# Layer 1's first rotation pair multiplied out of PSUM, and the group branch's output products moved behind the projections

## The chip, the cores and the metric

One Trainium2 chip, all 8 cores. Each core computes its own piece of the output and nothing is exchanged between cores. The metric is the device time of the slowest core, in microseconds (us). The kernel before took a median of 181.4 us in three runs (181.18 to 181.54).

## The reference, cut to what matters

Two branches work on the same normalised input and are added to it at the end. The *group branch* is grouped attention with 8-wide heads, a window of 32 and a feed-forward with GELU. The *layer branch* is two layers of local attention with 8 heads of 64 and a window of 64, each followed by a gated feed-forward. The change is in the second of these layers (layer 1), in the part that makes queries and keys:

```python
q, k, v = jnp.split(shift_token(x) @ wqkv, 3, axis=-1)
q = l2norm(q) * q_scale            # k likewise, with k_scale
q = q * cos * scale + rotate_half(q) * sin * scale
k = k * cos / scale + rotate_half(k) * sin / scale
```

and where the group branch's last product is added in: `x + gelu(h2 @ Wf1 + bf1) @ Wf2 + bf2`.

## The kernel before, in words

A core holds 640 tokens, features on the 128 partitions and tokens along the free axis, in two chunks: chunk 0 has tokens 0 to 383 (from 64 on where layer 1 is concerned, so 320 wide), chunk 1 the last 256. The kernel is written as one hand-ordered instruction stream for each engine, with semaphores between them.

**Projections.** For each layer and chunk there are eight products of 128 features (`query_key`, k = 0 to 7; four of keys, then four of queries, by `qk_tile`). TensorE writes them into a ring of four PSUM banks (`RING`, `product`, `bank_free`). For each product ScalarE (`raw_tile`) makes a scaled copy into the SBUF buffer `both` (line 1098) and then the squares into `sq` (line 1102); the second frees the bank. The squares are summed over each head by TensorE (`sum_squares`, line 552), floored by VectorE (`floor_sums`, line 1590), turned (`turn_sums`) and made into inverse norms by ScalarE (`guess_norms`) and VectorE (`norms`).

**Rotation.** Products go in pairs. When both copies of a pair are there, SyncE issues two DMAs (line 426) that write the copy with even and odd partitions exchanged into the other half of the pair's place in `both`. There are four such places, so the copy of pair p waits until pair p-4 has been rotated (semaphore `turned`). VectorE then multiplies copy and exchanged copy by the two rotary tables in one instruction (`times_tables`, line 1362) and later adds the halves into `qk` (`rotated`, line 1373), which counts up `turned`. A layer has eight pairs: q = 0 to 3 in chunk 0, q = 4 to 7 in chunk 1. VectorE's loop over q runs `times_tables(q)` and then `rotated(q-1)`.

**Around the change.** At the end of layer 0 TensorE makes the last feed-forward tiles, then two projections of layer 1 ahead of time (`AHEAD` = 2, the products k = 0 and 1 of chunk 0), then the feed-forward's output of chunk 1. VectorE finishes the gated tile `gated(1, 2)` (line 1694), adds that output (`mlp_sum(1)`, line 1704) and shifts the tokens (`shift`). ScalarE loads an activation table and copies and squares the two early products. In layer 1 TensorE's order is projections k = 2, 3, then `a_output(0)` (line 880, the last product of the group branch for chunk 0), k = 4, 5, `sum_squares`, k = 6, 7, `a_output(1)`, and then the eight projections of chunk 1. VectorE adds each `a_output` (`group_output`, line 1572) after `rotated(0)` and `rotated(2)`. TensorE waits for both additions (semaphore `a_added`) before the value products `values(0)` to `values(4)`. After them come the turning of the norms (`turn_norms`, line 916), their spreading over partitions (`spread_norms`, line 926), VectorE's `scale` (line 1626), and the window attention.

Of the kernel before, what the change touches and what calls it, by code (L numbers as in the profile page):

```python
# [61 lines left out]

AHEAD = 2

STAGES = [("a_proj", 8)]
for _l in range(LAYERS):
    STAGES += [(f"qk{_l}0", B_QK if _l == 0 else B_QK - AHEAD)]
# [34 lines left out]
def qk_tile(k):  # L102

    return (k + 4) % B_QK


def values_use(l, t):
# [48 lines left out]
def bc(l, c, k):  # L156

    return from_place(c, 0 if l == 0 and k < 4 else Q0)
# [35 lines left out]
def program(nc, x, first, group, turns, fold, late, wb, tabs, cbf, out):  # L194
    ctx = ExitStack()
    with ctx:
# [3 lines left out]
        def sem(name):  # L200
            return ctx.enter_context(nc.semaphore(name))
# [22 lines left out]
        def doubled(mask, windows, repeat):  # L224
# [83 lines left out]
        tok_norm, row_norm = sem("tokens_normed_twice"), sem("tokens_normed")  # L308
        mm_full = sem("product_ready")
        drained = [sem(f"bank{b}_drained") for b in range(RING)]  # L310
        raw_rdy, prod_rdy, sum_rdy, turned = (sem(n) for n in (
            "raw_copied", "rotary_products", "group_sums_rotated", "rows_rotated"))
        a_centred = sem("group_sum_centred")
# [53 lines left out]
        def rows_pair(l, c, k):  # L367

            return (l * CHUNKS + c) * B_QK // 2 + k // 2

        def side_n(l, c, k):
            return (l * CHUNKS + c) * 4 + k

        def on(l, t):

            return l * TILES + t
# [28 lines left out]
        with nc.Block() as block:  # L405

            @block.sync
            def _(sp):
                for c, tt in enumerate(CHUNK_TILES):
                    sp.dma_start(x_tok[:, tt[0]:tt[-1] + 1, :], x[:, tt[0]:tt[-1] + 1, :]).then_inc(x_in[c], 16)  # L410
                sp.dma_start(group_s[:, :], group).then_inc(group_in, 16)
                sp.wait_ge(group_in, 16)
                for dst, src, signal in (
                        (cbf_s[:, :], cbf, mask_in), (wb_s[:, 0, :], wb[:, 0, :], wb0_in),
                        (tab_s[:, 0:4, :], tabs, tab_b_in), (fold_s[:, :], fold, fold_in),
                        (late_s[:, :], late, late_in), (wb_s[:, 1, :], wb[:, 1, :], wb1_in)):
                    sp.dma_start(dst, src).then_inc(signal, 16)


                for two in range(LAYERS * CHUNKS * B_QK // 2):  # L420
                    jb, slot = 2 * two, 2 * two % RAWS
                    l, c, k = jb // (CHUNKS * B_QK), jb // B_QK % CHUNKS, jb % B_QK
                    w = width(bc(l, c, k))
                    sp.wait_ge(raw_rdy, jb + 2)
                    for r in range(2):
                        sp.dma_start(both[r::2, slot // 2, 1, :, 0:w], both[1 - r::2, slot // 2, 0, :, 0:w])\
                          .then_inc(rot_rdy[slot // 2], 16)
                    if c == CHUNKS - 1 and k == B_QK - 2:
                        if l:
                            sp.wait_ge(win_heads, on(l, 0))  # L430
                        for cc, tt in enumerate(CHUNK_TILES):
                            t0, t1 = tt[0], tt[-1] + 1
                            for t in tt:
                                taken(sp, values_use(l, t))
                            u0, u1 = max(t0, 1), min(t1, TILES - 1)
                            sp.dma_start(vS[64:128, u0:t1, :], vB[0:64, u0:t1, :]).then_inc(v_shifted[cc], 16)
                            sp.dma_start(vS[0:64, t0 + 1:u1 + 1, :], vB[64:128, t0:u1, :]).then_inc(v_shifted[cc], 16)
                for c, tt in enumerate(CHUNK_TILES):
                    sp.wait_ge(out_rdy, c + 1)
                    t0, t1 = max(tt[0], 1), tt[-1] + 1  # L440
                    if c == 0:
                        sp.dma_start(out[0:P - START, :], x_tok[START:P, 0, :]).then_inc(out_done, 16)
                    sp.dma_start(out[t0 * P - START:t1 * P - START, :].rearrange("(t p) d -> p t d", p=P),
                                 x_tok[:, t0:t1, :]).then_inc(out_done, 16)
                sp.wait_ge(out_done, 16 * (CHUNKS + 1))
# [59 lines left out]
            def _(pe):  # L505
# [368 lines left out]
                def a_output(c):  # L874
                    w = width(gc(c))
                    pe.wait_ge(a_hidden_gelu, c + 1)
                    if c == 0:
                        pe.wait_ge(hidden_gelu, 5)
                    for f in range(A_FF):
                        mm = pe.matmul(head_bank[c][:, 0:w], wf2_s[:, f, :], a_hid[:, f, gc(c)], start=(f == 0), stop=(f == 3))  # L880
                    mm.then_inc(a_summed, 1)
# [29 lines left out]
                for l in range(LAYERS):  # L911
# [20 lines left out]
                    if l:  # L932
                        pe.wait_ge(shift_rdy, l * 4 + 1)
                        for k in range(AHEAD, B_QK):
                            query_key(l, 0, k)
                            if k == 3:
                                a_output(0)
                            if k == B_QK - 1:
                                a_output(1)
                            if k == 5:  # L940
                                sum_squares(l, 0, 0)
                        pe.wait_ge(shift_rdy, l * 4 + 2)
                    for k in range(B_QK):
                        if l or k >= 2:
                            query_key(l, 1, k)
                        if l and k == 0:
                            sum_squares(l, 0, 1)
                        if k == 4:
                            turn_sums(l, 0)
                        if l == 0 and k < ROPE_TILES:  # L950
                            keep_warm(ROPE_WARM, bank[:, 5, 0:CH])
# [119 lines left out]
            def _(act):  # L1071
# [19 lines left out]
                def raw_tile(l, c, k):  # L1091

                    i, jb, w = qk_use(l, c, k), pair(l, c, k) - 4, width(bc(l, c, k))
                    act.wait_ge(mm_full, i + 1)
                    if jb >= RAWS:
                        act.wait_ge(turned, (jb - RAWS) // 2 + 1)
                    g = V_L + l * VL_N + VL_QS + qk_tile(k) // 4
                    act.activation(both[:, jb % RAWS // 2, 0, jb % 2, 0:w], bank[:, i % RING, 0:w], ACT.Identity,  # L1098
                                   scale=vec_s[:, g:g + 1]).then_inc(raw_rdy, 1)
                    if jb >= SQUARES:  # L1100
                        act.wait_ge(ss_done, (jb - SQUARES) // 4 + 1)
                    act.activation(sq[:, jb % SQUARES, 0:w], bank[:, i % RING, 0:w], ACT.Square).then_inc(drained[i % RING], 1)  # L1102
# [234 lines left out]
            def _(dve):  # L1337
# [8 lines left out]
                def group_rotate(c, k):  # L1346
# [3 lines left out]
                    for n, b in enumerate((V_BQ, V_BQR) if k else (V_BK, V_BKR)):  # L1350
                        dve.wait_ge(mm_full, i + n + 1)
                        dve.scalar_tensor_tensor(both[:, c, n, k, 0:w], bank[:, (i + n) % RING, 0:w], vec_s[:, b:b + 1],
                                                 tab_s[:, 4 + n, s], ALU.add, ALU.mult).then_inc(drained[(i + n) % RING], 1)

                def times_tables(l, q):

                    c, k = q * 2 // B_QK, q * 2 % B_QK
                    n, s, r = rows_pair(l, c, k), bc(l, c, k), 2 if k < 4 else 0
                    w = width(s)
                    z = both[:, n % (RAWS // 2), :, :, 0:w]  # L1360
                    dve.wait_ge(rot_rdy[n % (RAWS // 2)], 32 * (n // (RAWS // 2) + 1))
                    dve.tensor_tensor(z, z, tab_s[:, r:r + 2, s].unsqueeze(2).to_broadcast([P, 2, 2, w]),  # L1362
                                      ALU.mult).then_inc(prod_rdy, 1)

                def rotated(l, q):

                    c, k = q * 2 // B_QK, q * 2 % B_QK
                    n, s = rows_pair(l, c, k), bc(l, c, k)
                    t, w = qk_tile(k), width(s)
                    if l and q == 0:  # L1370
                        dve.wait_ge(win_scored, on(l, 0))
                    dve.wait_ge(prod_rdy, n + 1)
                    dve.tensor_tensor(qk[:, t:t + 2, s], both[:, n % (RAWS // 2), 0, :, 0:w],  # L1373
                                      both[:, n % (RAWS // 2), 1, :, 0:w], ALU.add).then_inc(turned, 1)

# [208 lines left out]
                for l in range(LAYERS):  # L1584
# [47 lines left out]
                        for n in steps_:  # L1632
                            norms(c, n)

                    for q in range(B_QK):
                        times_tables(l, q)
                        if l == 0 and q == 0:
                            even(2)
# [5 lines left out]
                            norm_steps(0, (3, 4))  # L1644
                        elif q == 7:
                            norm_steps(0, (6,))
                        if q:
                            rotated(l, q - 1)
                        if q == 5:
                            norm_steps(0, (2,))  # L1650
# [4 lines left out]
                            group_biases()  # L1655
                        if q == 1 + l:
                            floor_sums(0)
                        if l and q in (1, 3):
                            group_output(q // 2)
                    norm_steps(1, (0, 1, 2))  # L1660
                    rotated(l, B_QK - 1)
                    norm_steps(1, range(3, NORM_STEPS))
# [57 lines left out]
                    if l == 0:  # L1720
                        mlp_sum(0)
                    gated(1, 2)
                    if l:
                        dve.wait_ge(branches_met, CHUNKS)
                        mlp_sum(0)
# [167 lines left out]
```

## Time and profile before

| | before |
|---|---|
| median of 3 runs | 181.4 us (181.18 to 181.54) |
| the profiled execution | 180.48 us |
| its span on the slowest core | 178.7 us (177.1 to 178.7 over the 8 cores) |
| TensorE busy | 159.6 us, 89% |
| VectorE busy | 125.1 us, 70% |
| ScalarE busy | 113.8 us, 64% |
| granted TensorE clock | 1.00 on all cores |

The busy shares are averages over many stages. In the span's 40 slices TensorE is at eight or nine tenths nearly throughout, while VectorE is full in some stages and half idle in others, so that which engine decides differs from stage to stage. The stage that the change touches runs from 105 to 137 us. DMAs are idle there but for the exchanges, the program's own instructions, and at its end the shifting of the values.

### The profile page before, as it was taken

Reading aid. Unit: us, or ns where it says so; the run is one execution under the profiler, and the core shown is the slowest. Engines: PE = TensorE matmul, PEld = TensorE weight load, DVE = VectorE, ACT = ScalarE, POOL = GpSimd, SP = SyncE. Lnnn points to the kernel's source line nnn. Section 1 sums busy time; section 2 is a strip of 40 time slices with the busy share of each in tenths; the row PEclk is TensorE's granted clock in tenths of the full one; section 3 lists DMA queues with packets and bytes.
Section 4 is the critical chain, followed back from the end, with each engine's and each line's share of the span. In section 5 each row is a group of like instructions: output and inputs, shape, how many; then the busy total and the mean of one; then the engine's idle time right before and its main releaser. Section 6 shows DMA issues by size and latency. Waiting matters only on the chain.

```text
span 178.7 us, 4125 instructions; the slowest of 8 cores (177.1 to 178.7 us)
## 1 busy us (share of the span) xinstructions
PE 159.6 (89%) x1593; PEld 106.5 (60%) x1593; DVE 125.1 (70%) x272; ACT 113.8 (64%) x310; POOL 20.4 (11%) x32
## 2 busy tenths in 40 slices
PE   0599989999989999999899989988889988798992
PEld 0368667665555446567896658654224756686781
DVE  1847797437999958999626562879997899553353
ACT  2614766996585636989645688646551899945830
POOL 6024592000000000023100000000000022200000
PEclk9999999999999999999999999999999999999999
DMA  6499980025223071000000002332344000000002
GB/s 140 114 264 322 318 286 6 6 96 205 86 72 105 0 192 47 4 0 4 2 4 0 2 0 73 130 107 104 117 119 116 4 2 4 0 6 0 0 4 59
DMA packets 7039, 13.92 MB, mean 78 GB/s; under 512 B 848, under 2 KB 5332, under 8 KB 6636
## 3 DMA queue, kind: packets, MB, share of 16 engines
q1 hardware_dynamic: 6840, 13.50, 24.8%
q8 instruction: 13, 0.21, 0.5%
q10 hardware_dynamic: 180, 0.15, 0.3%
q14 instruction: 6, 0.05, 0.1%
HBM read 6.44 MB, written 0.26 MB: 38 GB/s over the span
## 4 chain that ended last, share of the span: by engine, by line
PE 51%; DVE 28%; ACT 9%; DMA 6%; issue 4%; SPq 1%; POOL 1%; ACTq 0%; DVEq 0%
PE bank L516 13%; DVE both L1362 6%; PE bank L1006 6%; PE bank L859 5%; DMA both<-both 4%; DVE qk L1373 4%; DVE negb L1453 3%; PE bank L804 3%; PE bank L763 3%; PE bank L780 3%; PE bank L510 2%; ACT a_prob L1172 2%; PE bank L634 2%; ACT both L1098 2%; DMA x_tok<-x 2%
## 5 line engine op out<-in xcount | busy, mean ns | idle before, releaser
L1362 DVE TENSOR_TENSOR both<-both,tab_s 128x1024 f32<-128x1024 f32 (+2 forms) x16 | 22.2, 1387 | 6.3 <-DMA both<-both 6.3
L1172 ACT ACTIVATE a_prob<-bank,negb,inv_norm 128x128 f32<-128x128 f32 x40 | 17.9, 471 | 8.3 <-DVE negb L1450 7.2
L1098 ACT ACTIVATE both<-bank,first_s 128x256 f32<-128x256 f32 (+2 forms) x32 | 16.4, 513 | 8.6 <-PE bank L516 4.4
L516 PE MATMUL bank<-hT,wb_s 128*128 128x256 f32 (+2 forms) x64 | 19.9, 426 | 1.1 <-DVE hT L1514 0.7
L502 POOL TENSOR_TENSOR a_prob<-a_prob,recb 128x512 f32<-128x512 f32 x6 | 6.2, 1039 | 120.0 <-DVE recb L1482 120.0
L516 PEld LDWEIGHTS bank<-hT,wb_s 128*128 128x128 f32 x64 | 11.0, 189 | 6.4 <-issue 1.7
L1102 ACT ACTIVATE sq<-bank 128x256 f32<-128x256 f32 (+2 forms) x32 | 13.5, 422 | 0.0
L780 PE MATMUL bank<-first_s,a_prob 128*128 128x128 f32 x72 | 11.2, 283 | 1.8 <-DVE a_prob L1470 1.2
L1179 ACT ACTIVATE a_prob<-bank,negb,inv_norm 128x128 f32<-128x128 f32 x32 | 12.8, 495 | 0.0
L1373 DVE TENSOR_TENSOR qk<-both 128x512 f32<-128x512 f32 (+2 forms) x16 | 12.3, 768 | 0.0
L1006 PE MATMUL bank<-hT,w_g 128*128 128x256 f32 (+5 forms) x48 | 12.1, 394 | 0.0
L510 PE MATMUL bank<-idle_s 128*128 128x512 bf16 (+2 forms) x41 | 11.2, 356 | 0.0
L763 PE MATMUL bank<-qk 64*64 64x128 f32 x288 | 11.0, 275 | 0.0
L763 PEld LDWEIGHTS bank<-qk 64*64 64x64 f32 x288 | 8.6, 132 | 3.9 <-issue 3.9
L516 PE MATMUL bank<-wb_s,hT 128*128 128x512 f32 x20 | 10.5, 624 | 0.0
L1453 DVE TENSOR_REDUCE negb<-bank 128x8 f32<-128x1024 f32 x8 | 9.7, 1218 | 1.0 <-PE bank L763 1.0
L1274 ACT ACTIVATE vB<-bank 128x512 f32<-128x512 f32 x10 | 5.9, 592 | 6.9 <-PE bank L516 6.8
L1006 PEld LDWEIGHTS bank<-hT,w_g 128*128 128x128 f32 (+1 forms) x48 | 8.5, 178 | 2.8 <-DVE hT L1502 0.3
L780 PEld LDWEIGHTS bank<-first_s,a_prob 128*128 128x128 f32 x72 | 7.7, 140 | 3.9 <-DVE a_prob L1470 1.9
L1694 DVE SCALAR_TENSOR_TENSOR oT<-bank,bias,sq 128x256 f32<-128x256 f32 (+5 forms) x12 | 5.8, 499 | 5.8 <-ACT sq L1314 5.7
L859 PE MATMUL bank<-oT,late_s 128*128 128x128 f32 (+2 forms) x64 | 9.2, 286 | 0.6 <-ACT oT L1198 0.6
L1198 ACT ACTIVATE oT<-bank 128x512 f32<-128x512 f32 (+1 forms) x10 | 5.9, 588 | 5.5 <-PE bank L804 5.5
(179 smaller groups left out, 341.3 us busy)
## 6 DMA issues: line engine op xcount, KB each, us to landing
both<-both SPq DMA_DIRECT2D x16, 128.0 KB, 2.1
both<-both SPq DMA_DIRECT2D x12, 160.0 KB, 2.2
wb_s<-wb SPq DMA_DIRECT2D x2, 768.0 KB, 12.7
tab_s<-tabs SPq DMA_DIRECT2D x1, 1280.0 KB, 10.4
late_s<-late SPq DMA_DIRECT2D x1, 1152.0 KB, 17.1
fold_s<-fold SPq DMA_DIRECT2D x1, 1098.0 KB, 14.3
vS<-vB SPq DMA_DIRECT2D x4, 256.0 KB, 3.1
both<-both SPq DMA_DIRECT2D x4, 192.0 KB, 2.8
```

The costliest lines, as they stand in the source:

```text
L510: pe.matmul(free, idle_s[:, 0:P], idle_s[:, 0:free.shape[1]], start=True, stop=True, skip_group_check=True)
L516: mm = pe.matmul(bank[0:m, i % RING, 0:n], lhs, rhs, start=(q == 0), stop=(q == len(parts) - 1))
L763: mm = pe.matmul(o, qk[r, h, q0:q0 + 64], qk[r, 4 + h, q0 - B_WIN:q0 + 64], start=False, stop=(h == 3), skip_group_check=True)
L780: mm = pe.transpose(turn_bank[g][:, h * P:(h + 1) * P], prob[:, t % 2, g, h, :], ident_s[:, :])
L859: mm = pe.matmul(dst[:, a - s.start:z - s.start], wob_s[:, l, f, :], oT[:, f, a:z], start=(f == 0), stop=(f == 3), skip_group_check=True)
L1006: pe.matmul(bank[0:w, hidden_place(l, c, f, part), 0:width(fc(l, c))], w1_g[:, l, o:o + w], hT[:, fc(l, c)], start=True, stop=True).then_i ...
L1098: act.activation(both[:, jb % RAWS // 2, 0, jb % 2, 0:w], bank[:, i % RING, 0:w], ACT.Identity, scale=vec_s[:, g:g + 1]).then_inc(raw_rdy, 1)
L1102: act.activation(sq[:, jb % SQUARES, 0:w], bank[:, i % RING, 0:w], ACT.Square).then_inc(drained[i % RING], 1)
L1172: ins = act.activation(prob[:, t % 2, 0, h, :], s_bank[t % 2][:, 0, h * P:(h + 1) * P], ACT.Exp, bias=negb[:, t % 2, 0, h:h + 1], scale=scale,
L1362: dve.tensor_tensor(z, z, tab_s[:, r:r + 2, s].unsqueeze(2).to_broadcast([P, 2, 2, w]), ALU.mult).then_inc(prod_rdy, 1)
L1373: dve.tensor_tensor(qk[:, t:t + 2, s], both[:, n % (RAWS // 2), 0, :, 0:w], both[:, n % (RAWS // 2), 1, :, 0:w], ALU.add).then_inc(turned, 1)
L1453: link(dve.tensor_reduce(b_, s_bank[t % 2].rearrange("p g (h k) -> p g h k", h=4), AX_X, ALU.max, negate=True))
```

## The change

Three edits go together.

1. The first pair of layer 1 (k = 0 and 1 of chunk 0, the early products) gets no scaled copy by ScalarE and no `times_tables`. Instead VectorE multiplies each product, straight out of PSUM, by its scale and by both tables in one instruction (`bank_products`), behind `gated(1, 2)` and ahead of `mlp_sum(1)`. ScalarE only squares the two products, after `bank_products`.
2. The exchange of this pair takes the second product (value times sine table) instead of the raw copy, and puts it into a free part of `vB`. `rotated` subtracts it from the first product. The loop of layer 1 then starts with `rotated(0)` and goes on with pair 1.
3. `a_output(0)` goes from behind k = 3 to behind k = 7 of chunk 0, and `a_output(1)` from behind k = 7 to behind k = 3 of chunk 1. VectorE's two `group_output`s go from q = 1 and 3 to q = 3 and 5.

```diff
+def product_first(l, c, k):
+    return l == 1 and c == 0 and k < PRODUCTS            # PRODUCTS = 2
+def raw_n(l, c, k):
+    return (l * CHUNKS + c) * B_QK + k - l * PRODUCTS
...
+        def swapped(k, w):
+            q = k // 2
+            return vB[:, :, :].rearrange("p t e -> p (t e)")[:, q * 2 * CH:(q + 1) * 2 * CH].rearrange("p (j w) -> p j w", j=2)[:, :, 0:w]
...  SyncE
-                    sp.wait_ge(raw_rdy, jb + 2)
+                    if product_first(l, c, k):
+                        sp.wait_ge(half_products, k + 2)
+                        sp.wait_ge(win_heads, on(l, 0))
+                        dst, src = swapped(k, w), both[:, slot // 2, 1, :, 0:w]
+                    else:
+                        sp.wait_ge(raw_rdy, raw_n(l, c, k) + 2)
+                        dst, src = both[:, slot // 2, 1, :, 0:w], both[:, slot // 2, 0, :, 0:w]
                     for r in range(2):
+                        sp.dma_start(dst[r::2], src[1 - r::2]).then_inc(rot_rdy[slot // 2], 16)
...  TensorE, layer 1
-                            if k == 3:
+                            if k == B_QK - 1:
                                 a_output(0)
-                            if k == B_QK - 1:
-                                a_output(1)
...  (the loop over k of chunk 1)
+                        if l and k == 3:
+                            a_output(1)
...  ScalarE, raw_tile
+                    if product_first(l, c, k):
+                        act.wait_ge(half_products, k + 1)
+                    else:
...                        (the wait for turned and the scaled copy, as before)
...  VectorE
+                def bank_products(l, k):
+                    i, s, m = qk_use(l, 0, k), bc(l, 0, k), rows_pair(l, 0, k)
+                    w, g = width(s), V_L + l * VL_N + VL_QS + qk_tile(k) // 4
+                    dve.wait_ge(mm_full, i + 1)
+                    dve.wait_ge(turned, m - RAWS // 2 + 1)
+                    dve.scalar_tensor_tensor(both[:, m % (RAWS // 2), :, k % 2, 0:w],
+                                             bank[:, i % RING, 0:w].unsqueeze(1).to_broadcast([P, 2, w]),
+                                             vec_s[:, g:g + 1], tab_s[:, 2:4, s], ALU.mult, ALU.mult).then_inc(half_products, 1)
...  rotated
+                    if product_first(l, c, k):
+                        dve.wait_ge(rot_rdy[n % (RAWS // 2)], 32 * (n // (RAWS // 2) + 1))
+                        dve.tensor_tensor(qk[:, t:t + 2, s], both[:, n % (RAWS // 2), 0, :, 0:w], swapped(k, w),
+                                          ALU.subtract).then_inc(turned, 1)
+                        return
...  the loop
-                    for q in range(B_QK):
+                    if l:
+                        for k in range(AHEAD, PRODUCTS):
+                            bank_products(l, k)
+                        for q in range(PRODUCTS // 2):
+                            rotated(l, q)
+                    first = l * PRODUCTS // 2
+                    for q in range(first, B_QK):
...
-                        if q:
+                        if q > first:
                             rotated(l, q - 1)
...
-                        if l and q in (1, 3):
-                            group_output(q // 2)
+                        if l and q in (3, 5):
+                            group_output(q // 2 - 1)
...  the end of layer 0
                     gated(1, 2)
+                    if l == 0:
+                        bank_products(1, 0)
+                        bank_products(1, 1)
```

## Rows read from the trace of the kernel before

**Rows 1.** All cores: span and mean granted clock.
```profile
core 1: 178.7 us, clock 1.000
core 3: 178.1 us, clock 1.000
```
**Rows 2.** Chain that ended last, 104 to 142 us: start, duration, what.
```profile
110.41 1.75 PE bank L880 x8
...
113.48 0.54 ACT both L1098
...
114.03 0.59 SPq L426
...
114.67 3.30 DMA both<-both
...
133.36 0.19 DVE rsp L1616
```
**Rows 3.** VectorE in order of time: start, duration, form, idle before.
```profile
106.66 0.48 DVE L1694 SCALAR_TENSOR_TENSOR oT<-bank,bias,sq 85x256 f32<-85x256 f32 x1
109.36 0.48 DVE L1704 SCALAR_TENSOR_TENSOR xT<-bank,first_s,xT 128x256 f32<-128x256 f32 x1 [2.22 <-PE bank L516]
...
112.03 1.49 DVE L1362 TENSOR_TENSOR both<-both,tab_s 128x1280 f32<-128x1280 f32 x1 [1.56 <-DMA both<-both]
114.04 1.49 DVE L1362 TENSOR_TENSOR both<-both,tab_s 128x1280 f32<-128x1280 f32 x1 [0.51 <-DMA both<-both]
115.45 0.82 DVE L1373 TENSOR_TENSOR qk<-both 128x640 f32<-128x640 f32 x1
116.18 0.48 DVE L1572 SCALAR_TENSOR_TENSOR aT<-bank,first_s,aT 128x260 f32<-128x260 f32 x1
117.99 1.49 DVE L1362 TENSOR_TENSOR both<-both,tab_s 128x1280 f32<-128x1280 f32 x1 [1.33 <-DMA both<-both]
...
120.61 1.48 DVE L1362 TENSOR_TENSOR both<-both,tab_s 128x1280 f32<-128x1280 f32 x1
...
127.29 1.23 DVE L1362 TENSOR_TENSOR both<-both,tab_s 128x1024 f32<-128x1024 f32 x1
```
**Rows 4.** ScalarE in order of time, same columns.
```profile
106.54 1.28 ACT L1332 ACT_TABLE_LOAD   x1
...
109.90 0.53 ACT L1098 ACTIVATE both<-bank,first_s 128x320 f32<-128x320 f32 x1 [0.47 <-PE bank L516]
110.33 0.43 ACT L1102 ACTIVATE sq<-bank 128x320 f32<-128x320 f32 x1
110.65 0.53 ACT L1098 ACTIVATE both<-bank,first_s 128x320 f32<-128x320 f32 x1
...
112.73 0.53 ACT L1098 ACTIVATE both<-bank,first_s 128x320 f32<-128x320 f32 x1 [1.23 <-PE bank L516]
```
**Rows 5.** TensorE in order of time, same columns.
```profile
106.69 1.34 PE L516 MATMUL bank<-hT,wb_s 128*128 128x320 f32 x4 [0.67 <-DVE hT L1514]
...
109.16 1.24 PE L516 MATMUL bank<-hT,wb_s 128*128 128x320 f32 x4
110.24 1.92 PE L880 MATMUL bank<-apart_s,late_s 128*128 128x260 f32 x8
...
127.17 2.84 PE L516 MATMUL bank<-wb_s,hT 128*128 128x512 f32 x6
```
**Rows 6.** Core 3, VectorE in order of time.
```profile
114.94 1.49 DVE L1362 TENSOR_TENSOR both<-both,tab_s 128x1280 f32<-128x1280 f32 x1 [2.13 <-DMA both<-both]
```
**Rows 7.** DMA queues, core 1, 115 to 115.5 us: packets, MB, share of 16 engines.
```profile
q8 instruction: 1, 0.02, 11.4%
```
**Rows 8.** The exchange's issues (L426), whole span.
```profile
DMA to landing us min/median/max: 2.1/2.1/3.3
```
**Rows 9.** VectorE's groups by form, whole span: busy, mean ns, idle before.
```profile
L1352 DVE SCALAR_TENSOR_TENSOR both<-bank,first_s,tab_s 128x352 f32<-128x352 f32 x4 | 2.3, 584 | 2.8 <-PE bank L516 2.8
```
**Rows 10.** Busy time in a stretch: PE, PEld, DVE, ACT, POOL, clock, DMA, GB/s.
```profile
122.00:126.00 4.00, 2.97 (x19) 1.18 (x17) 4.00 (x6) 2.67 (x9) 0.00 (x0) 1.00 0.24 84
```

More of the change, by code:

```diff
@@ L63 @@
 AHEAD = 2
+PRODUCTS = 2
 STAGES = [("a_proj", 8)]
@@ L310, in program @@
         drained = [sem(f"bank{b}_drained") for b in range(RING)]
+        half_products = sem("bank_times_tables")
         raw_rdy, prod_rdy, sum_rdy, turned = (sem(n) for n in (
@@ L423, in _ @@
                     w = width(bc(l, c, k))
-                    sp.wait_ge(raw_rdy, jb + 2)
+                    if product_first(l, c, k):
[5 more added lines that the diff above has]
+                        dst, src = both[:, slot // 2, 1, :, 0:w], both[:, slot // 2, 0, :, 0:w]
                     for r in range(2):
-                        sp.dma_start(both[r::2, slot // 2, 1, :, 0:w], both[1 - r::2, slot // 2, 0, :, 0:w])\
-                          .then_inc(rot_rdy[slot // 2], 16)
+                        sp.dma_start(dst[r::2], src[1 - r::2]).then_inc(rot_rdy[slot // 2], 16)
                     if c == CHUNKS - 1 and k == B_QK - 2:
@@ L1094, in raw_tile @@
                     act.wait_ge(mm_full, i + 1)
[L1095 to L1099, printed above, removed]
+                    if product_first(l, c, k):
+                        act.wait_ge(half_products, k + 1)
+                    else:
+                        if jb >= RAWS:
+                            act.wait_ge(turned, (jb - RAWS) // 2 + 1)
+                        g = V_L + l * VL_N + VL_QS + qk_tile(k) // 4
+                        act.activation(both[:, jb % RAWS // 2, 0, jb % 2, 0:w], bank[:, i % RING, 0:w], ACT.Identity,
+                                       scale=vec_s[:, g:g + 1]).then_inc(raw_rdy, 1)
                     if jb >= SQUARES:
@@ L1371, in rotated @@
                         dve.wait_ge(win_scored, on(l, 0))
-                    dve.wait_ge(prod_rdy, n + 1)
+                    if product_first(l, c, k):
[3 more added lines that the diff above has]
+                        return
+                    dve.wait_ge(prod_rdy, n + 1 - l * PRODUCTS // 2)
                     dve.tensor_tensor(qk[:, t:t + 2, s], both[:, n % (RAWS // 2), 0, :, 0:w],
```

## The prediction

> **What bounds the kernel now.** First the clock and spans of the cores: every core is at the full one of TensorE's two levels (2.4 GHz), the slowest is core 1 [rows 1]. Its profiled execution took 180.48 us, 0.92 under the median of 181.4; I work out a difference from this trace and take it off the median. Then the chain that ended last, from 104 to 142 us [rows 2]. The reader sees it run through TensorE's projections and `a_output(0)` (1.75 us), ScalarE's copy of a projection, SyncE's issue, an exchange of 3.30 us, and from 118 us until 133.5 only VectorE. So in layer 1's rotation VectorE is the bound once the third pair has come, and before that the exchanges are. VectorE in order of time says how much it idles before that [rows 3]: 1.56 us for pair 0, 0.51 for pair 1, 1.33 for pair 2, in all 3.40 us; from 117.99 on there is no gap. ScalarE and TensorE in order of time show why pair 2 is late: ScalarE waited 1.23 us for product k = 4 [rows 4], and TensorE made `a_output(0)` before it, 1.76 us from 110.24 to k = 4 at 112.00 [rows 5].
>
> **Part 1, the products out of PSUM.** It removes one `times_tables` of 1.49 us, 1.41 from start to start [rows 3], from VectorE's work behind 110.5 us, and two scaled copies of 0.53 us from ScalarE [rows 4]. It adds two instructions with 640 results each. The trace has none like it, so bounds: not under 0.82 us (a plain addition of 640 from SBUF [rows 3]), not over 1.49 (1280 results). The nearest row is the same kind with a PSUM operand, 0.584 us for 352 [rows 9]; with 0.48 for 256 [rows 3] the slope is about 1.05 ns, and 0.584 + 288 x 1.05 ns = 0.89 us. I take 0.89, or 1.7 for both back to back. Where do they lie? The two early products begin at 106.69, about 0.6 us each [rows 5], VectorE is free at 107.14, and then it idled 2.22 us for the feed-forward's output at 109.36 [rows 3]. So they run from 107.4 to 109.1 and fit into that idle time, with 0.2 to spare. Cost: nothing. If the cover is gone, everything on VectorE behind it is late by the excess, and ScalarE too: its squares wait for them (now done at 109.6), and it is due at 109.90 for k = 2 [rows 4], a margin of 0.3.
>
> The exchange of pair 0 can start when the second instruction has ended, 109.1. Before, it started when the copies were done: the second began 0.75 us after 107.84, the table load's end [rows 4] (the step between two tiles is 0.75: 109.90 to 110.65), so it ended at 109.1 as well. The exchange moves as many bytes and lands at 112.0 as before. VectorE then only subtracts (0.82) and idles from 112.85 to 114.04, as pair 1 lands when it did: k = 2 and 3 stand behind the feed-forward's output on TensorE, which doesn't move. So the 1.41 us taken away turn into waiting at first. SyncE has the same number of issues; its new wait for the window heads is over long before.
>
> **Part 2, the order on TensorE.** With `a_output(0)` behind k = 7, products k = 4 and 5 follow k = 3 at once (110.24 and 110.78, 0.54 each by the step of rows 5). Their banks are free: k = 4 needs the square of k = 1 (109.6), k = 5 the output added at 109.84. Now ScalarE paces: copies at 109.90, 110.65, then 111.40 and 112.15, the last ending at 112.68. Before, the second copy of pair 2 began at 113.48 [rows 2] and ended at 114.01. The pair is 1.33 us earlier. SyncE finished issuing pair 1 at 112.4 and is free. From copy to multiplication took 117.99 - 114.01 = 3.98 us; with that, pair 2 is multiplied at 112.68 + 3.98 = 116.66. VectorE has ended pair 1 at 115.45 and waits for it.
>
> A point on this 3.98. The landing took 3.30 us where the median of the exchanges is 2.1 [rows 8], and a packet of the program's own instructions ran on one DMA engine just then, 11.4% of 16 engines in half a microsecond, or 0.91 us [rows 7]. On core 3 it is pair 1 that was late: VectorE waited 2.13 us there [rows 6] against 0.51. So each core loses 1.2 to 1.6 us to such a fetch, at one pair or the other. The fetch hangs on TensorE's place in its program, and the number of instructions ahead of that place is nearly the same after the change, as is their time. I leave the delay in the sum. The Trainium skill's "Runtime: NRT & Kernel Launch", section "Instruction fetch mechanics", has blocks of 16 KiB fetched while the engine goes on, at a cost that is mostly hidden. The trace agrees for TensorE itself, but not for the exchanges that share the DMA engines. By that rule alone pair 2 would land about 1.1 us sooner, and the result would be the large gain below.
>
> **Part 3, the group outputs on VectorE.** Two instructions of 0.48 us, 0.40 from start to start [rows 3], move back two rounds each. At the fourth `times_tables` (120.61 [rows 3]) one of them was done and now is not. It starts at 119.28, 1.33 earlier, but with that 0.40 still owed: 0.93 net. At the seventh (127.29) both are done in both kernels, and the gain is 0.93: 126.36. Do the later exchanges keep up? Pair 3's copies end near 114.2, pair 4's near 117.4, each with more than 2.9 us to its use, and the copies that wait for a place in `both` wait for VectorE, which is earlier. Yes.
>
> The second `group_output` now ends at about 126.4, and TensorE waits for it before `values(0)`. That began at 127.17, on its own account [rows 5], so it can begin 0.75 earlier, not 0.93. The value products and the two turnings of norms behind them then run 0.75 ahead on TensorE, VectorE's last norm step (133.36 [rows 2]) 0.93 ahead; they meet at the spreading of the norms. Everything behind it is a fixed chain. On core 3, where pair 1 ends the wait, the same order gives: pair 1 unchanged, then the rotation of pair 0 (0.73 from start to start) is already behind VectorE and one output is postponed but owed: 0.73 at VectorE, 0.55 on TensorE. I take 0.8 for the slowest core, 181.4 - 0.8 = 180.6 us.
>
> **The rivals.**
>
> *The exchange escapes the fetch.* Pair 2 lands 2.9 us after its copy, at 115.6, and VectorE goes on almost without a gap: 1.1 us more, less what TensorE's side gives away. 181.4 - 1.9 = 179.5. For it: the fetch already hits different pairs on different cores, so small shifts decide. Against: pairs 1 to 3 now lie closer together, and all eight cores must escape.
>
> *The new instructions are dear.* At 1.49 us each they end at 110.3, the output at 109.36 comes about 0.9 late, ScalarE's k = 2 is late by 0.75, and pairs 1 and 2 with it. 0.8 - 0.75 leaves nothing: 181.3. For it: one operand is read twice over from PSUM, which no row shows. Against: every row on VectorE goes by about 1.05 ns for each result.
>
> *The additions gate the values (slower).* The wait for both `group_output`s was over at 123.2 and is now at the end of round 5. It decides from the moment that the second ends behind 127.17. Had VectorE gained nothing, it would end at 127.29 + 0.40 = 127.7, and TensorE would run 0.5 late through five value products and the norms, with no slack behind: 181.9. For it: the place is real, and its margin is just the gain of part 2. Against: 1.33 us of earlier copies stand in rows 4 and 5.
>
> *The clock falls (slower).* TensorE's thinnest 4 us were 2.97 busy at a granted clock of 1.00 [rows 10]. Between `a_output(1)`, now ending near 119.5, and the values at 126.4 it would have about 4 us of work in 7. If the clock went to 1.2 GHz, the three value products from 127.17 (2.84 us [rows 5]) would take twice that and the time would be near 184. The Trainium skill's "TensorE: Matmul & The Clock Gate", section "HAM oscillation", warns that waits between bursts of matmuls halve the clock. That no stretch of this trace shows a lower clock speaks against it.
>
> **How the numbers follow.** Chances: forecast 0.52, fetch escaped 0.16, dear instructions 0.16, gate 0.12, clock 0.04. A difference under 0.2% (0.36 us) can't be told from none here. The forecast's own range is 180.2 to 181.1, with a small part of it, 0.06, inside 0.36. Faster: 0.46 + 0.16 = 0.62. Same: 0.06 + 0.16 = 0.22. Slower: 0.12 + 0.04 = 0.16. The range, 179.4 to 181.8, holds the forecast, most of the escape and of the dear case, and a part of the gate; it leaves out the clock.
>
> **What would show it.** Right: two instructions of 0.8 to 0.95 us between 107 and 109.4; the subtraction at 112.0 with over 1 us of waiting behind it; k = 4 on TensorE at 110.2; pair 2's multiplication near 116.7; `values(0)` near 126.4 behind VectorE. Wrong: the feed-forward's addition later than 109.5; pair 2 still near 118; `values(0)` behind 127.2; a granted clock below 1 between 122 and 135.

## The result and the profile after

The changed kernel takes 181.03 us in the median (18 executions), the kernel before 181.69 in the runs beside it. The ratio is 0.9963 with a 95% interval of 0.9946 to 0.9979, so it is faster by 0.67 us, or 0.37%. (Medians here and below are over all executions; the ratios leave out those in which the cores of one die ran at a lower clock and longer, and where the two disagree the ratio counts.) Forecast were 0.8 us and 180.6 us.

The spans of the cores, with each one's granted clock:

```profile
core 0: 178.4 us, clock 0.999
core 1: 177.0 us, clock 1.000
...
core 3: 179.5 us, clock 0.990
```

Core 3 is the slowest only because of an earlier stage: it starts the feed-forward's addition at 111.48 us, the other seven between 108.48 and 109.39. Its granted clock was low between 26 and 30 us, far ahead of the change (core 3; busy time of PE, PEld, DVE, ACT, POOL, then granted clock, DMA share, GB/s):

```profile
26.00:28.00 2.00, 2.00 (x29) 1.50 (x20) 1.13 (x2) 0.57 (x2) 2.00 (x2) 0.64 0.42 156
28.00:30.00 2.00, 2.00 (x16) 1.83 (x15) 0.88 (x2) 0.55 (x2) 0.14 (x1) 0.51 0.00 0
```

A difference of this size between cores, and between executions, hides a change of half a microsecond. So beside the time I use one stage on all eight cores: from the start of the **feed-forward's addition** (chunk 1 of layer 0) to the start of VectorE's **last norm step** in layer 1. Everything that the change touches and that could move the end lies in between. In the kernel before, core 1's was 109.36 to 133.36 [rows 2, 3], 24.00 us. From the last norm step to the end of the span it is 45.2 to 45.8 us on every core of every kernel of this study.

VectorE of core 0 after the change, in order of time (start, duration, form, idle before), with its stage of 133.07 - 108.85 = 24.22 us the longest:

```profile
107.02 1.68 DVE L1388 SCALAR_TENSOR_TENSOR both<-bank,first_s,tab_s 128x640 f32<-128x640 f32 x2 [0.39 <-PE bank L540]
108.85 0.49 DVE L1752 SCALAR_TENSOR_TENSOR xT<-bank,first_s,xT 128x256 f32<-128x256 f32 x1 [0.16 <-PE bank L540]
111.70 0.83 DVE L1411 TENSOR_TENSOR qk<-both,vB 128x640 f32<-128x640 f32 x1 [1.73 <-DMA vB<-both]
113.52 1.49 DVE L1399 TENSOR_TENSOR both<-both,tab_s 128x1280 f32<-128x1280 f32 x1 [1.00 <-DMA both<-both]
117.34 1.49 DVE L1399 TENSOR_TENSOR both<-both,tab_s 128x1280 f32<-128x1280 f32 x1 [2.33 <-DMA both<-both]
...
133.07 0.17 DVE L1658 TENSOR_TENSOR rsp<-nw,rsp 128x16 bf16<-128x16 f32 x1
```

The reader sees the two products with the tables as one row of 1.68 us, ended before the addition, which starts 0.16 us after them because TensorE has just delivered; the subtraction (L1411); pair 1 on time; and pair 2 coming after 2.33 us of waiting (1.33 on core 1 before [rows 3]). On core 3 the same wait is 0.70 us:

```profile
118.43 1.49 DVE L1399 TENSOR_TENSOR both<-both,tab_s 128x1280 f32<-128x1280 f32 x1 [0.70 <-DMA both<-both]
```

What differs is one transfer. The DMA queues of core 0 from 113 to 116 us (packets, MB, share of 16 engines), and the exchanges issued in that stretch with the median time to landing:

```profile
q8 instruction: 1, 0.02, 5.0%
...
both<-both SPq DMA_DIRECT2D x2, 160.0 KB, 4.2
```

The one packet of the instruction queue is a block of TensorE's program. It takes 5.0% of 16 engines for 3 us, that is 2.4 us on one engine [rows 7 had 0.91], and the two DMAs of pair 2's exchange land 4.2 us after their issue instead of about 2.2. Over the eight cores the block took 0.90, 1.20, 1.39, 1.51, 1.99, 2.19, 2.22 and 2.42 us, and VectorE waited 0.70, 1.17, 1.28, 1.33, 1.61, 2.04, 2.14 and 2.33 us for pair 2, in the same order of the cores.

Core 3's chain that ended last (start, duration, what) shows what took the place of VectorE:

```profile
115.45 2.95 DMA both<-both
...
127.78 0.40 DVE aT L1614
...
128.23 2.84 PE bank L540 x6
131.07 0.22 PE bank L584 x2
131.29 0.86 PE bank L540 x2
```

Before, VectorE carried the chain until the last norm step [rows 2]. Now the chain leaves VectorE at the second group output (L1614) for TensorE's value products, which waited 0.56 us for it.

How the stage follows from pair 2 can be read off all sixteen cores of the two profiles. In the kernel before, the last norm step comes 15.36 to 15.38 us behind pair 2's multiplication, in the changed kernel 15.72 or 15.73. The 0.36 us more go with a group output that VectorE used to make ahead of pair 2 and now makes behind it. The multiplication itself comes 8.64 us behind the addition in the mean before, and 7.75 after: 0.89 us sooner, less 0.36, is the stage's gain of 0.53.

### The profile page after: what moved, and what is told of

It reads as the page before. It is cut to its first block, busy times and chain, and to the rows that moved or that the text cites. A ratio compares the mean times of both kernels' runs of the same rounds, so it can differ in the third digit from the quotient of the medians.

```text
span 179.5 us, 4127 instructions; the slowest of 8 cores (177.0 to 179.5 us)
## 1 busy us (share of the span) xinstructions
PE 160.9 (90%) x1593; PEld 108.5 (60%) x1593; DVE 125.5 (70%) x273; ACT 113.0 (63%) x308; POOL 20.4 (11%) x32
## 4 chain that ended last, share of the span: by engine, by line
PE 53%; DVE 24%; ACT 10%; DMA 5%; issue 4%; SPq 1%; POOL 1%; ACTq 0%; DVEq 0%
PE bank L540 15%; PE bank L1030 6%; DVE both L1399 5%; PE bank L883 5%; DVE negb L1495 3%; DMA both<-both 3%; PE bank L828 3%; PE bank L787 3%; PE bank L804 3%; DVE qk L1415 3%; PE bank L534 2%; PE bank L658 2%; ACT a_prob L1199 2%; ACT both L1125 2%; PE bank L950 2%
## 5 line engine op out<-in xcount | busy, mean ns | idle before, releaser
L1399 DVE TENSOR_TENSOR both<-both,tab_s 128x1024 f32<-128x1024 f32 (+2 forms) x15 | 20.7, 1377 | 4.4 <-DMA both<-both 4.4
L1125 ACT ACTIVATE both<-bank,first_s 128x256 f32<-128x256 f32 (+2 forms) x30 | 15.4, 514 | 6.4 <-DVE qk L1415 3.7
L1415 DVE TENSOR_TENSOR qk<-both 128x512 f32<-128x512 f32 (+2 forms) x15 | 11.4, 763 | 0.0
```

## The experiments

The stage (mean of eight cores, lowest to highest) and the time against the kernel before:

| kernel | stage, us | ratio of times, 95% interval |
|---|---|---|
| before | 24.01 (23.88 to 24.19) | |
| the whole change | 23.48 (22.68 to 24.22) | 0.9963 (0.9946 to 0.9979) |
| e1 products only | 23.82 (23.64 to 24.13) | 0.9953 (0.9923 to 0.9982) |
| e2 order only | 23.36 (22.65 to 24.06) | 0.9931 (0.9903 to 0.9959) |
| e3 whole, all fetches moved | 21.87 (21.85 to 21.89) | 0.9939 (0.9900 to 0.9978) |
| e4 before, all fetches moved | 22.89 (22.84 to 23.00) | 0.9969 (0.9936 to 1.0002) |
| e5 whole, late fetches moved | 21.87 (21.85 to 21.90) | 0.9879 (0.9857 to 0.9902) |
| e6 order, late fetches moved | 22.55 (22.55 to 22.56) | 0.9910 (0.9882 to 0.9938) |
| e7 products, late fetches moved | 22.85 (22.82 to 22.87) | 0.9938 (0.9916 to 0.9960) |
| e8 before, late fetches moved | 22.88 (22.86 to 22.93) | 0.9932 (0.9903 to 0.9961) |
| e9 as e5, second output sooner | 21.87 (21.84 to 21.89) | 0.9889 (0.9845 to 0.9932) |
| e10 as e5, products uncovered | 25.06 (24.54 to 25.65) | 1.0077 (1.0040 to 1.0113) |

### One part of the change at a time

**e1, the products alone.** The changed kernel with its outputs put back:

```diff
-                            if k == B_QK - 1:
+                            if k == 3:
                                 a_output(0)
+                            if k == B_QK - 1:
+                                a_output(1)
...
-                        if l and k == 3:
-                            a_output(1)
...
-                        if l and q in (3, 5):
-                            group_output(q // 2 - 1)
+                        if l and q in (1, 3):
+                            group_output(q // 2)
```

> The products out of PSUM alone; both group outputs stay where they were on TensorE and VectorE. Theory 1 (the gain comes from the third pair being ready sooner, the multiplication taken away only turns into waiting): product k = 4 still stands behind the group output, the third pair is multiplied 8.5 us or more after the feed-forward's addition as before, and the time is 0 to 0.3 us under the kernel before. Theory 2 (the gain is the multiplication taken off VectorE): 0.6 us or more under the kernel before, and putting the outputs back costs nothing.

**e2, the order alone.** The kernel before with the same moves the other way, and nothing of the products.

> The order alone: group outputs behind the projections and two rounds later on VectorE, first pair copied and multiplied as before. Theory 1: the third pair's copies end some 1.3 us sooner, its multiplication starts 7.3 to 8.5 us behind the feed-forward's addition, and the time is 0.4 to 0.8 us under the kernel before, as with the whole change. Theory 2: no gain, 0 to 0.2 us, since VectorE has the same work.

The two whole times, 0.9953 and 0.9931, have intervals that overlap, and e1's of 0.85 us under the kernel before fits the rival better than my theory. e2's, 1.25 us under it, is above what either theory had. Both times are some 0.6 us lower than the gain of their stages accounts for, and that wasn't explained. The stage says less: 0.19 us gained by e1 and 0.65 by e2, with single cores from 22.65 to 24.06. In e1 core 1, pair 2 is multiplied at 117.99, 8.77 us behind its addition (109.22), as late as before; what the multiplication saved has become a wait of 2.20 us:

```profile
113.90 1.49 DVE L1399 TENSOR_TENSOR both<-both,tab_s 128x1280 f32<-128x1280 f32 x1 [1.02 <-DMA both<-both]
117.99 1.49 DVE L1399 TENSOR_TENSOR both<-both,tab_s 128x1280 f32<-128x1280 f32 x1 [2.20 <-DMA both<-both]
```

In e2 pair 2 comes with no wait on core 6 and after 1.44 us on core 5. That is one program in one execution, so neither part could be priced while the fetch of TensorE's program seemed to be in the way. That it was is what the next two runs test.

### Moving the fetch

**e3 and e4.** TensorE's program is fetched block by block, so products added early in it move every later fetch ahead. 36 tiny ones go where TensorE waits for its first load:

```diff
                 pe.wait_ge(idle_set, 1)
+                for _ in range(36):
+                    pe.matmul(bank[0:32, 7, 0:32], idle_s[:, 0:32], idle_s[:, 0:32], start=True, stop=True, skip_group_check=True)
                 pe.wait_ge(tab_a_in, 16)
```

> The changed kernel with 36 tiny products of zeros put at TensorE's start, where it waits for the first load; they move every later fetch of TensorE's program ahead by 72 instructions, so that the one now at 113 to 116 us comes at about 105, where no exchange runs. If the fetch is what delays the third pair: its wait on VectorE falls from 1.2 to 2.3 us to under 0.3, it is multiplied 6.2 to 6.5 us behind the feed-forward's addition, and the kernel is 1.0 to 2.0 us faster than the changed kernel without them. If the exchanges delay each other and the fetch is a bystander: the wait stays at 1.2 us or more and the time stays within 0.3 us.

> The same 36 tiny products in the kernel before. Fetch theory: neither the second nor the third pair comes late, the two waits become 0.5 us and under 0.3 us, and the kernel gains 0.8 to 1.5 us on the kernel before. Bystander theory: no change within 0.3 us.

In the stage both came out as the fetch theory has it, though the fetch moved less far than planned: it starts 1.1 us ahead of the addition in e3, at about 109 us and not 105, and 0.3 to 0.9 us behind it in e4. On all eight cores of e3 it is 21.9 us, within 0.04, where the changed kernel spread over 1.5. Core 1 of e3, where the two multiplications of pairs 1 and 2 follow each other without a gap:

```profile
110.32 0.49 DVE L1754 SCALAR_TENSOR_TENSOR xT<-bank,first_s,xT 128x256 f32<-128x256 f32 x1 [0.16 <-PE bank L540]
113.16 0.83 DVE L1413 TENSOR_TENSOR qk<-both,vB 128x640 f32<-128x640 f32 x1 [1.73 <-DMA vB<-both]
115.00 2.98 DVE L1401 TENSOR_TENSOR both<-both,tab_s 128x1280 f32<-128x1280 f32 x2 [1.01 <-DMA both<-both]
119.09 1.48 DVE L1401 TENSOR_TENSOR both<-both,tab_s 128x1280 f32<-128x1280 f32 x1
```

In the time my expectation was missed: e3 is 0.24% under the changed kernel by the ratios (0.9939 and 0.9963), not 0.6 to 1.1%; and e4 gained 0.31% (0.56 us, with an interval that reaches 1.0002, so it isn't clear of nothing) where 0.8 us or more was expected. In e3 the addition came late, at 110.3 instead of 108.5 on core 1. A small part of it, about 0.3 us, is the first exchange of layer 0, which now met a fetch. Its multiplication in e3:

```profile
41.65 1.76 DVE L1401 TENSOR_TENSOR both<-both,tab_s 128x1536 f32<-128x1536 f32 x1 [3.23 <-DMA both<-both]
```

and in the changed kernel, also core 1, where the second multiplication (44.05 us in e3) had waited too:

```profile
38.72 1.76 DVE L1399 TENSOR_TENSOR both<-both,tab_s 128x1536 f32<-128x1536 f32 x1 [1.83 <-DMA both<-both]
42.22 1.76 DVE L1399 TENSOR_TENSOR both<-both,tab_s 128x1536 f32<-128x1536 f32 x1 [1.02 <-DMA both<-both]
```

The rest, about 1.5 us by which ScalarE's first copy of layer 0 is late in e3, lies in the group attention; its cause was not looked into.

**e5 to e8.** So the fetches ahead of layer 1 alone were moved, by an edit in layer 0's window attention that takes about as long as what it replaces:

```diff
-                            keep_warm(WINDOW_WARM, head_bank[1])
+                            keep_warm(WINDOW_WARM if l else 1, head_bank[1])
+                            for _ in range(0 if l else 36):
+                                pe.matmul(head_bank[1][0:32, 0:32], idle_s[:, 0:32], idle_s[:, 0:32], start=True, stop=True,
+                                          skip_group_check=True)
```

It was made in the changed kernel (e5), in e2 (e6), in e1 (e7) and in the kernel before (e8).

> The changed kernel; in layer 0's window attention three of four warming products of zeros are replaced by 36 tiny ones in about the same time, which adds 33 products to TensorE's program there and so moves only the fetches behind it: the one in layer 1's rotation comes about when the feed-forward's addition starts or earlier, ahead of the first exchange, and layer 0's exchanges see what they saw before. If the fetch is the cause of the third pair's lateness: from the feed-forward's addition to VectorE's last norm step 21.9 us on every core (22.7 to 24.2 in the changed kernel), the addition at 108.5 to 109.5 us, and the time 1.0 to 2.0 us under the changed kernel's. If the gain of the stage is lost again elsewhere: the same stage, but the addition comes late.

> The order alone, with the same 36 tiny products. Undisturbed, the third pair is there at 6.3 us behind the addition, and now VectorE is the bound. If the multiplication taken off VectorE pays as soon as no exchange is late, this stage is 0.5 to 0.8 us longer than with the whole change (22.4 to 22.7 us). If the multiplication is hidden in any case, it is as long as with the whole change (21.9).

> The products alone, with the same 36 tiny products. If the order is what matters: the third pair is ready 7.5 us behind the addition as in the kernel before, its multiplication waits for it over 1 us, and the stage is as long as in the kernel before with its fetches moved (22.9 us) or up to 0.4 shorter. If the multiplication is what matters: 21.9 to 22.2 us.

> The kernel before with the same 36 tiny products. Fetch theory: the stage takes 22.9 us (24.0 before), with the additions of both outputs where they were, and the time is 0.8 to 1.3 us under the kernel before; the difference to the changed kernel with the same products is then the change's worth without the fetch, 1.0 us. If moving the fetches costs elsewhere what it gives here, no more than 0.3 us of it is left in the time.

All four hold in the stage, e7's at its upper end: the products alone give 0.03 us (22.88 to 22.85), the order alone 0.33 (22.55), both together 1.01 (21.87). In e7 the wait for pair 2 is 0.25 to 0.77 us, not over 1; the rest of it stands ahead of pair 1. In the profiled execution of e5, which took 182.61 us, cores 2 and 3 reach the addition late (113.63 and 111.49 us), after a lower granted clock at about 26 us as on core 3 above; their stages are 21.85 and 21.88 us like the others. Rows of e5, core 0:

```profile
110.08 0.48 DVE L1755 SCALAR_TENSOR_TENSOR xT<-bank,first_s,xT 128x256 f32<-128x256 f32 x1 [0.16 <-PE bank L540]
112.93 0.83 DVE L1414 TENSOR_TENSOR qk<-both,vB 128x640 f32<-128x640 f32 x1 [1.74 <-DMA vB<-both]
114.74 2.96 DVE L1402 TENSOR_TENSOR both<-both,tab_s 128x1280 f32<-128x1280 f32 x2 [0.99 <-DMA both<-both]
```

of e6, core 0, where pair 2 is ready too but VectorE is still at pair 1 and its rotation:

```profile
111.05 1.49 DVE L1365 TENSOR_TENSOR both<-both,tab_s 128x1280 f32<-128x1280 f32 x1 [1.52 <-DMA both<-both]
113.10 1.49 DVE L1365 TENSOR_TENSOR both<-both,tab_s 128x1280 f32<-128x1280 f32 x1 [0.56 <-DMA both<-both]
115.24 1.48 DVE L1365 TENSOR_TENSOR both<-both,tab_s 128x1280 f32<-128x1280 f32 x1
```

and of e7, core 1, where VectorE is free but pair 2 isn't there:

```profile
114.27 1.49 DVE L1402 TENSOR_TENSOR both<-both,tab_s 128x1280 f32<-128x1280 f32 x1 [0.40 <-DMA both<-both]
116.87 1.49 DVE L1402 TENSOR_TENSOR both<-both,tab_s 128x1280 f32<-128x1280 f32 x1 [0.71 <-DMA both<-both]
```

Each part alone meets the other's limit. Without the order, pair 2 comes 7.5 us behind the addition whoever waits for it. Without the products, VectorE gets to it at 6.8 us, though it is there sooner. Only together is it multiplied at 6.1 us. The fetch itself, moved, costs nothing in this stage. In e5 it runs from 1.1 us ahead of the addition, before the first exchange, and one engine was busy with it for 0.93 us (core 0, 108.5 to 110.5 us, share of 16 engines in 2 us):

```profile
q8 instruction: 1, 0.02, 2.9%
```

In e7 and e8, with the group outputs in their old places, it starts 0.3 to 0.8 us behind the addition instead and holds up pair 0 (e7, core 0, 109.15 to 111.2 us; the last two figures are KB and us to landing):

```profile
q8 instruction: 1, 0.02, 2.8%
...
vB<-both SPq DMA_DIRECT2D x2, 160.0 KB, 3.0
```

That costs their stages nothing, as pair 2, at 7.5 us, is later in any case.

e5 is also the version that beats both kernels: 179.24 us in the median beside 181.45, 2.2 us under the kernel before and, by the two ratios (0.9879 and 0.9963), 1.5 under the changed one. That is about what the stage gains (2.1 and 1.6 us), so the edit in layer 0 costs nothing that the times show.

### The new wait and the cover

**e9, the second group output one round sooner on VectorE**, on top of e5, to take away TensorE's new wait:

```diff
-                        if l and q in (3, 5):
-                            group_output(q // 2 - 1)
+                        if l and q in (3, 4):
+                            group_output(q - 3)
```

> The changed kernel with the 36 tiny products in layer 0, and the second group output added by VectorE one round sooner (round 4 instead of 5), so that TensorE's value products no longer wait for it. If the wait for the additions costs time: TensorE's idle 0.56 us ahead of the value products goes and the time falls by 0.3 to 0.5 us against the same kernel without this edit. If VectorE's norm steps are the later of two near-equal chains: the value products start 0.5 us sooner, the stage stays at 21.9 us, and the time is the same within 0.2 us (0.986 to 0.990 of the kernel before).

The second theory holds. TensorE in order of time, e5 core 5, addition at 108.35:

```profile
124.32 2.84 PE L540 MATMUL bank<-wb_s,hT 128*128 128x512 f32 x6 [0.56 <-DVE aT L1617]
```

and e9 core 5, addition at 109.78:

```profile
125.12 2.84 PE L540 MATMUL bank<-wb_s,hT 128*128 128x512 f32 x6
128.20 0.44 PE L584 MATMUL bank<-first_s,H_sb 128*128 128x128 f32 x2 [0.24 <-DVE H_sb L1635]
```

The value products start 15.34 us behind the addition instead of 15.97, and wait for VectorE's floor behind them instead. The stage stays at 21.87 us, on every core within 0.02 of e5's. That is what decides: the times, 0.9889 against 0.9879, have intervals too wide to exclude 0.3 us. The wait is not a cost by itself.

**e10, the products behind the addition**, on top of e5, to see what their cover is worth:

```diff
                     gated(1, 2)
-                    if l == 0:
-                        bank_products(1, 0)
-                        bank_products(1, 1)
...
                     mlp_sum(1)
+                    if l == 0:
+                        bank_products(1, 0)
+                        bank_products(1, 1)
```

> The same kernel with the 36 tiny products, but the two products with the tables come behind the feed-forward's addition and the shift of the tokens, without the 2.2 us of idle time as cover. If that cover is what makes them free: they run from 1.1 to 2.8 us behind the addition, ScalarE's squares wait for them and its copy of k = 2 comes some 2.3 us later, the exchanges of pairs 0, 1 and 2 with it, and the stage from the addition to the last norm step is 24.0 to 24.6 us instead of 21.9, 2 us or more slower. If there is slack behind them: under 22.9 us.

The first theory holds on four cores, with a stage of 24.54 to 24.58 us: there the cover is worth 2.7 us. On the other four it is 25.50 to 25.65, above the 24.6 expected, and the whole kernel becomes slower than the one before. Core 2, one of the first four:

```profile
108.55 0.48 DVE L1755 SCALAR_TENSOR_TENSOR xT<-bank,first_s,xT 128x256 f32<-128x256 f32 x1 [2.22 <-PE bank L540]
109.07 0.28 DVE L1552 COPY hT<-xT 64x256 f32<-64x256 f32 x1
109.37 0.29 DVE L1559 COPY hT<-xT 64x256 f32<-64x256 f32 x1
109.69 1.68 DVE L1391 SCALAR_TENSOR_TENSOR both<-bank,first_s,tab_s 128x640 f32<-128x640 f32 x2
114.38 0.83 DVE L1414 TENSOR_TENSOR qk<-both,vB 128x640 f32<-128x640 f32 x1 [3.01 <-DMA vB<-both]
```

What the other four lose besides, about 1.0 us, is TensorE's clock. ScalarE's late squares hold up TensorE's next projections, so that it idles for 2.1 us on all eight cores. On four of them, cores 3, 4, 6 and 7, the granted clock then falls to the lower of its two levels (1.2 GHz), and on the other four it doesn't. Core 3, then core 2, whose addition is 1.00 us earlier (columns as in rows 10):

```profile
110.00:112.00 2.00, 0.05 (x1) 0.00 (x0) 1.92 (x5) 0.34 (x1) 0.00 (x0) 1.00 0.00 0
112.00:114.00 2.00, 1.85 (x4) 1.13 (x5) 0.36 (x1) 1.65 (x6) 0.00 (x0) 0.67 0.16 60
114.00:116.00 2.00, 2.00 (x11) 0.54 (x9) 0.64 (x1) 1.75 (x6) 0.00 (x0) 0.50 0.53 194
```
```profile
109.00:111.00 2.00, 0.05 (x1) 0.00 (x0) 1.92 (x5) 0.34 (x1) 0.00 (x0) 1.00 0.00 0
113.00:115.00 2.00, 2.00 (x14) 0.96 (x12) 0.62 (x1) 1.94 (x7) 0.00 (x0) 1.00 0.54 195
```

The same six matmuls take 3.29 us on core 3 and 2.13 on core 2. Three to five cores have a mean clock of 0.991 or less in each of the six executions, so the measured 1.0077 holds this loss too.

## Why the prediction came out as it did

**The price and place of the products: right.** 0.89 us each was forecast, 0.88 is the mean on core 0 (1.68 for both back to back). They start 1.83 us ahead of the addition and end 0.16 ahead of it, where 0.26 was forecast. So the exchange of pair 0 lands 0.2 us later than before (core 0: 2.85 us behind the addition, 2.61 before), which the waiting behind it takes up: it is 1.0 us instead of the 1.2 forecast. e10 shows that this idle time, and not the instructions, decides.

**The multiplication that turns into waiting: right, and shown.** e7 against e8: 0.03 us for the products alone. What the prediction didn't say is that the multiplication comes to pay as soon as pair 2 is on time: e5 against e6, 0.68 us.

**Pair 2's copies 1.33 us sooner: right.** On core 3 the last one starts at 114.22, 2.74 us behind the addition, and on the others within 0.01 of that; the forecast was 112.15 - 109.36 = 2.79.

**Pair 2's multiplication: the step that was mis-sized.** I took the delay of the fetch over as it was, 3.98 us from copy to multiplication, which puts pair 2 at 7.30 us behind the addition. It came at 6.95, 7.33, 7.44, 7.50, 7.77, 8.22, 8.29 and 8.49. That the fetch would come at about the same time and still hit was right: it starts 4.2 to 4.5 us behind the addition on every core. That it keeps its size was not: it took 0.90 to 2.42 us instead of 0.92 to 1.45, and now it hits pair 2 on all eight cores, where before it hit pair 1 on four ([rows 6] is one of them) and pair 2 on the others. Why it takes longer was not settled. It now starts while pair 2's data begin to move, and shares an engine with them; in e2, where it starts 4.25 to 4.30 us behind the addition as well, it took 0.94 to 2.24 us, in e1 with the old order 0.88 to 1.66. On cores 0, 5 and 6 two of the prediction's own signs of being wrong came in: pair 2 at 8.2 to 8.5 us behind the addition, nearly as late as before, and the value products at 18.0 to 18.3, later than before. So the gain of the stage, forecast as 0.93 us or 0.73, is 0.53 in the mean, from 1.51 on core 3 to -0.34 on core 0. The gain in time, 0.67 instead of 0.8 us, has an interval from 0.4 to 1.0 that holds both. That it came out nearer to the forecast than the stage's gain did is luck, and no confirmation of 0.93.

**The group outputs on VectorE: right.** The forecast had 0.40 us still owed behind pair 2. Measured are 0.36: 15.73 us from pair 2 to the last norm step instead of 15.37. It goes with the order alone (15.72 in e6, 15.37 in e7). So it is pair 2's multiplication alone that the sum had wrong: 7.30 us behind the addition against 7.75 in the mean.

**The wait for the second output: right in place, its price too high.** The 0.56 us of TensorE's idle time stand in the trace, and the chain of core 3 goes through it. I took 0.13 us off for it (0.93 to 0.8). e9 shows, with the fetch moved, that nothing is gained by removing it.

**The rivals.** *The exchange escapes the fetch* did not happen in the changed kernel, but is what e5 makes: 2.2 us under the kernel before, where I had written 1.9. The Trainium skill's "Runtime: NRT & Kernel Launch", section "Instruction fetch mechanics", counts the cost of a block boundary as mostly hidden. For TensorE that fits: core 3 works without a gap from 114 to 118 us, with the fetch at 115.7. For the exchanges the measured cost is 1.6 us of this stage (23.48 to 21.87 between the changed kernel and e5), so here the measurement decides. *Dear instructions*: excluded by 0.88 us. *The gate as a loss*: only core 0's stage became longer than before, by 0.34 us. Pair 2 came as late there as before (8.49 us, 8.52 before), which was the fetch, and the 0.36 us of the owed output came on top; its value products start 0.62 us later than before, but its last norm step stands 15.73 us behind pair 2 as on every other core, so the gate added nothing. *The clock*: the granted clock stays at 1.00 through the stage on all eight cores, though TensorE is thin there (1.24 of 2 us busy from 126 to 128 us on core 3). In e10 it did fall, at another place.

## What to carry to other kernels

When an engine's instruction is taken away just ahead of a wait, ask whether the awaited transfer also comes sooner: here, with the fetch moved, the two parts were worth 0.03 and 0.33 us alone, and 1.01 together. Where a stage waits for short transfers, look among the DMA queues for the program's own fetches. They come at a place counted in instructions, so any edit of the longest instruction stream moves them, on or off the critical transfers, by more than the edit itself is worth. And a stage measured on all cores between two fixed instructions settles in one profile what the whole time could not settle in twelve executions.

## What the runs showed of the hardware that I had not expected

One fetched block, a single packet of 0.02 MB, keeps one of 16 DMA engines busy for 0.9 to 2.4 us. An exchange that meets it, two DMAs of 160 KB each, landed after 4.2 us instead of 2.2. In the same program it fell on different exchanges on different cores before the change. With the fetch off pairs 1 and 2 the stage is equal on all eight cores to 0.05 us in e3, e5, e6, e7 and e9, to 0.07 in e8 and to 0.16 in e4. In the changed kernel the fetch moved with the instruction count, by about 5.4 us for 36 added products, whether they stood at the start (e3) or in layer 0 (e5): from 4.2 us behind the addition to 1.1 ahead of it.

After the same 2.1 us of idle time on TensorE the granted clock fell on four cores of e10 and stayed on the other four, and where it fell the stage became 1.0 us longer. What makes the difference between the cores stayed open.
